# Second routing of a four-layer attention and expert kernel: three waits of the sending engine for its own sends

### What does this kernel compute?

```python
def _moe_forward(x, w_g, c_fc, c_proj):
    B, T, D = x.shape                      # 4, 512, 128
    N = B * T
    xf = x.reshape(N, D)
    logits = xf @ w_g
    topv, topi = jax.lax.top_k(logits, TOP_K)          # TOP_K = 2
    ...
    capacity = int(TOP_K * CAP_FACTOR * N / N_EXP)     # 1.25 * 2 * 2048 / 8 = 640
    ...
    mask = jax.nn.one_hot(jnp.swapaxes(topi, 0, 1), N_EXP, dtype=jnp.int32)
    rank = jnp.cumsum(mask.reshape(TOP_K * N, N_EXP), axis=0).reshape(TOP_K, N, N_EXP) - 1
    mask = mask * (rank < capacity)
    rank_sel = jnp.sum(mask * rank, axis=-1)
    ...
    exp_batches = jnp.einsum('nec,nd->ecd', sec_mask, xf)
    h = jax.nn.gelu(jnp.einsum('ecd,edh->ech', exp_batches, c_fc), approximate=False)
    exp_out = jnp.einsum('ech,ehd->ecd', h, c_proj)
    out = jnp.einsum('nec,ecd->nd', cb, exp_out)
```

### What does the change do?

Behind the eighth and the sixteenth send of the first choices, and behind the eighth send of the second choices, POOL waits until the semaphore `sent` shows that all that it has sent so far has landed. The number, order and content of the sends stay the same, as does the wait for all 32. `sent` has also counted two earlier gathers (the 32 that `SENT` holds beyond the 32 sends of 16 each).

```diff
@@ place("m2"), in stage(t) @@
                     pool.wait_ge(idx_ready, 4 * k + t + 1)
                     for c in range(C * t, C * t + C):
                         send(name, c)
+                    if t % 2:
+                        pool.wait_ge(sent, SENT - 16 * 2 * B * C + 16 * C * (t + 1))
                 return stage
...
             wavefront(make, SEQ2)
             pool.wait_ge(idx_ready, 2 * B + 1)
             for j in range(B * C, 2 * B * C):
+                if j == B * C + 8:
+                    pool.wait_ge(sent, SENT - 16 * 8)
                 send("m2", j)
             pool.wait_ge(sent, SENT)
             by_heads("L3")
```

### Where does the old version spend its time?

The page is one execution under the profiler, slowest core; times in us unless marked ns, Lnnn a source line. Parts: engine busy times, 40 slices in busy tenths (PEclk is TensorE's granted clock), DMA queues, the critical chain, the costliest instruction groups (busy, mean ns, idle before and its releaser), DMA issues.

```text
span 648.4 us, 8941 instructions
## 1 busy us (share of the span) xinstructions
PE 514.3 (79%) x3168; PEld 394.2 (61%) x3168; DVE 354.4 (55%) x1142; ACT 227.9 (35%) x435; POOL 246.6 (38%) x363
## 2 busy tenths in 40 slices
PE   3787893779589557795778969994599678999997
PEld 3543472668276333445567949994253376999997
DVE  4669528643886541489864124532874963333334
ACT  3541632223135410422333215440146143444441
POOL 4841777354425010284337743665380160000000
PEclk9789897559757987996657979998689957999999
DMA  8998600110840017800001123210900000000002
GB/s 285 331 149 177 240 2 16 50 34 24 272 142 2 0 33 196 253 7 0 2 17 50 51 71 80 60 40 26 251 2 1 0 2 0 1 1 2 2 1 65
DMA packets 63052, 47.57 MB, mean 73 GB/s; under 512 B 6150, under 2 KB 54869, under 8 KB 62880
## 3 DMA queue, kind: packets, MB, share of 16 engines
q1 hardware_dynamic: 59920, 41.54, 23.9%
q0 software_dynamic: 2656, 4.88, 2.4%
q10 hardware_dynamic: 432, 0.59, 0.3%
HBM read 34.75 MB, written 12.82 MB: 73 GB/s over the span
## 4 chain that ended last, share of the span: by engine, by line
PE 57%; DVE 22%; POOL 8%; issue 6%; DMA 3%; ACT 3%; POOLq 0%; ACTq 0%; DVEq 0%; SPq 0%
PE ps L1119 9%; PE ps L1078 6%; DVE st L1435 4%; POOL tok L2055 4%; PE ps L970 4%; PE ps L971 3%; PE ps L972 3%; DVE rz L1522 3%; PE ps L639 3%; PE ps L750 3%; PE ps L693 2%; PE ps L816 2%; PE ps L683 2%; PE ps L651 2%; DVE x L1802 2%
## 5 line engine op out<-in xcount | busy, mean ns | idle before, releaser
L1819 DVE SCALAR_TENSOR_TENSOR x<-ps,gate,x 128x128 f32<-128x128 f32 x128 | 36.1, 345 | 62.7 <-PE ps L1119 62.7
L1119 PEld LDWEIGHTS ps<-moe_w,big 128*128 128x128 f32 x512 | 63.1, 196 | 4.2 <-issue 1.8
L639 PE MATMUL ps<-con,xn 128*128 128x128 f32 x144 | 34.8, 388 | 38.4 <-DVE xn L1451 33.0
L1358 ACT ACTIVATE big<-ps,col 128x512 f32<-128x512 f32 x64 | 44.0, 688 | 58.8 <-PE ps L972 58.5
L1119 PE MATMUL ps<-moe_w,big 128*128 128x128 f32 x512 | 63.6, 279 | 0.3 <-DVE x L1810 0.3
L2131 POOL DMA_INDIRECT res<-qT,dest x43 | 42.0, 977 | 46.7 <-DVE qT L1794 39.4
L1293 ACT ACTIVATE xn<-x,negmean,rstd 128x128 f32<-128x128 f32 x56 | 24.6, 485 | 99.6 <-POOL negmean L1951 99.6
L1946 POOL TENSOR_SCALAR rstd<-mv 128x4 f32<-128x4 f32 x44 | 10.4, 237 | 121.1 <-DVE mv L1438 120.1
L639 PEld LDWEIGHTS ps<-con,xn 128*128 128x128 f32 x144 | 23.9, 200 | 50.8 <-DVE xn L1451 50.5
L1949 POOL TENSOR_TENSOR rstd<-rstd,half 128x4 f32<-128x4 f32 x44 | 46.0, 1044 | 0.0
L1522 DVE RECIPROCAL rz<-ps 128x512 f32<-128x512 f32 x12 | 40.2, 3346 | 9.6 <-PE ps L769 9.4
(11 more groups left out here) (316 smaller groups left out, 1186.3 us busy)
## 6 DMA issues: line engine op xcount, KB each, us to landing
ring<-in_ew SPq DMA_DIRECT2D x20, 256.0 KB, 5.1
moe_w<-in_m0w SPq DMA_DIRECT2D x16, 256.0 KB, 6.1
moe_w<-in_m2w SPq DMA_DIRECT2D x16, 256.0 KB, 5.6
big<-res SPq DMA_DIRECT2D x12, 256.0 KB, 4.4
tok<-zero SPq DMA_DIRECT2D x1, 2580.0 KB, 27.4
big<-tok SPq DMA_DIRECT2D x7, 322.5 KB, 3.2
res<-zero SPq DMA_DIRECT2D x1, 2048.0 KB, 28.4
moe_w<-in_ew SPq DMA_DIRECT2D x8, 256.0 KB, 5.7
```

Of the source, the lines that this page charges most:

```text
L639: last = nc.tensor.transpose(ps[2 * t][:, cols(c)], from_, ident)
L1119: last = mm(ps[7 - i % 2][:, cols(c)], big[:, f, i % B, cols(c)], w[:, e, F + P * f:F + P * f + P], start=f == 0, stop=f == FC - 1)
L1358: A(big[:, f, i % B, :], ps[(i * FC + f) % 6][:, :], fn, bias=V(bias, e * FC + f)).then_inc(h_act, 1)
```

### How fast was the old version?

| | before |
|---|---|
| time, median of 3 executions | 649.96 us (649.6 to 651.3) |
| time of the profiled execution | 650.18 us |
| span of the profile | 648.4 us |
| PE busy | 514.3 us (79%) |
| DVE busy | 354.4 us (55%) |
| POOL busy | 246.6 us (38%) |
| ACT busy | 227.9 us (35%) |
| the 32 sends (L2055): busy, mean | 31.4 us, 980 ns |
| the 32 sends (L2055): idle just before them | 18.1 us |

### What was predicted before the run?

The prediction took POOL's back-to-back sends to bound the kernel. Three stops of 1.75 us added 5.2 us, with nothing back, for 655.1 us, range 653.3 to 656.8 us.

### What happened to the run time?

New time over old: 1.0086, so slower.

| | before | after |
|---|---|---|
| time, median of 10 executions | 650.63 us (649.5 to 651.76) | 656.05 us (655.01 to 657.62) |
| time of the profiled execution | 650.18 us | 655.14 us |
| span of the profile | 648.4 us | 653.3 us |
| the 32 sends: idle just before them | 18.1 us | 23.6 us |

The ratio is 1.0086, with a 95% interval of 1.0072 to 1.0099: slower by 0.9%, 5.4 us by the medians.

A forecast was written before the change was run, and what follows sets the result against it.

The forecast's parts named there:

- That the sends bound the kernel here: POOL's 32 sends: back to back, 1.27 us from start to start, no slack, PE going on just behind the last landing.
- The price of a stop: At each added wait on POOL: landing 2.25 plus wake-up 0.77 minus usual step 1.27, so 1.75 us.
- The 0.77 us: POOL's waking and preparing of the next send, taken from an indirect DMA that waited for DVE's copy: 0.77 us.
- Nothing comes back: Sends and later clock: no queue for a pause to drain, landings staying at median 2.3 us, so nothing regained.
- That everything behind the last landing is shifted as a block: PE after the sends: idle some 5 us longer, but already back at granted clock 0.56, so little more lost.
- The sum: Whole kernel: three stops of 1.75 us, 5.2 us all on the chain, giving 655.1 us.

### Why was the prediction right, and where a step of it was off?

**The main cause.** POOL's chain of 32 sends sets when the experts' table is complete, and there is no slack in it. Each of the three waits makes POOL stand until the last send has landed (2.3 us after its start) and then prepare the next one (0.76 us), in place of a step of 1.28 us. In the trace the three steps are 3.05, 3.50 and 3.11 us, 5.8 us more than usual; the time from the first send to PE's restart grew from 42.17 to 47.92 us, and the kernel took 656.05 us against 650.63.

**That the sends bound the kernel here** was right. 29 of the 32 had waited for nothing but the engine itself, and whatever was added between them reached PE's restart in full: it came 1.63, 1.71, 5.75 and 13.13 us later after the first send with three waits that leave out the last send, with one stop, three stops and seven stops.

**The price of a stop** was put at 2.25 + 0.77 - 1.27 = 1.75 us. Measured were 1.77, 2.22 and 1.83 us here, and 1.80 us on average with seven stops (1.88 with what three slower sends added). The 2.22 us had a send of 1.31 us ahead of it, where 0.97 is usual. The parts were separated as well. With the same three waits, but for sends landed long ago, the kernel took 649.46 us beside 649.96 us of the kernel before, and no step was longer: neither the instruction nor the wake-up costs anything if the wait is already met. With waits for all but the last send the steps were 1.96, 1.78 and 1.77 us, where 2.25 + 0.77 us from the start of the seventh send give 1.75 us; the first is 0.2 us above it. The 0.77 us had been borrowed from another scatter that waited for DVE, and it was the same when a landing ended the wait.

The Trainium skill, "DMA: Bandwidth & Descriptors", section "Anatomy of one DMA — SWDGE (gpsimd) path", gives such a transfer a fixed 2.0 us, most of it the receipt of the write, and says that semaphore waits are done on the issuing sequencer before dispatch. The trace agrees with the size, a median landing of 2.3 us after the send's start, and with the place of the wait, for the preparation began only behind the landing; how the 2.3 us divide, no run here shows.

**Nothing comes back** was right. With a pause behind each four sends the median send took 971 ns and the median landing 2.3 us, as without pauses. Nor did the clock of the expert stage gain: in the 60 us from its first matmul the granted clock was 0.97 before and after.

**That everything behind the last landing is shifted as a block** was the step that was off. The argument was that PE already comes back at the low clock, so that little more can be lost. It comes back at the low clock (granted clock 0.50, 1.2 GHz) in both, but how long the clock stays low after that differs. Before, the level of 0.50 ended 2.7 us after PE's restart, inside the nine filler matmuls that PE runs behind its wait, which took 3.44 us and were nearly hidden by the 3.3 us in which the first rows of the table come back. With three stops it ended 3.7 us after the restart, the fillers took 3.92 us, and the experts began 0.48 us later than the block shift gives. With one stop alone it ended 4.4 us after it, and the loss was 0.82 us. With seven stops, and an idle PE for 17.64 us, it ended 3.2 us after it, and the loss was only 0.25 us. So it is not the length of the idle time that counts but where the restart falls against the changes of the clock. Shown by removal, in one trace each: with more fillers ahead of the wait the clock stayed at 1.00, and one stop then cost 1.65 us from the first send to the experts, about the POOL part alone, where it had cost 1.71 + 0.82 us. By the medians of the whole kernel that stop cost 1.4 us and not 4.0, though the 1.4 is uncertain by more than 1 us.

The Trainium skill, "TensorE: Matmul & The Clock Gate", section "What's actually happening", calls the gate's activity window free-running, so that the moment of the change depends on where in it the first matmul lands. That the low level ended 2.7, 3.2, 3.7 and 4.4 us after the restart, in no order of the idle time, agrees with it.

**The sum** was 5.2 us, for 655.1 us from a base of 649.96. The trace has 5.75 us on the sends, 0.48 us on the fillers and 0.28 us later, 6.5 us from the first send on. The profiled execution began its sends 1.6 us earlier than the one before, at the same instructions, which is scatter and brings the span to +4.9 us. The medians of ten executions differ by 5.4 us. That the sum comes within 0.2 us of this is partly luck: against the 6.5 us of the trace it is 1.3 us short, 0.55 of it on the stops, 0.48 on the fillers and 0.28 later.

**What stays open.** From the experts to the end, the kernels with stops took 0.28 to 0.66 us longer than the kernel before, and with the clock held up to the experts one stop still left 1.1 us there. A kernel whose waits were all met had 0.31 us as well. A cost of the stops and the scatter of single traces can't be told apart there. Most of the 1.1 us lies in two stretches of layer 3, in which both kernels run the same instructions, and in both the clock was lower in the kernel with the stop: 88 to 94 us behind the first matmul of the experts the granted clock was 0.57 with the stop and 0.70 without, 130 to 170 us behind it 0.62 and 0.66. So the same cause, work that falls differently against the changes of the clock, is likely there too, but no run tested it.

### What carries over to other kernels?

A wait for one's own last DMA in a stream of back-to-back issues that bounds the kernel cost landing plus preparation minus one step here, about 1.8 us with a step of 1.28 us, times the number of such waits. A wait for transfers that had landed long before cost nothing, so a limit on sends in flight can be free if it trails by a few sends: four was enough here, one was not. When work moves by a few microseconds past an idle PE, allow some tenths of a microsecond to one for where its restart falls against the clock, even if it comes back at the low level both times.

### What did the runs show of the hardware that was not expected?

- PE idle for 6.20 us lost more behind its restart (0.82 us) than PE idle for 17.64 us (0.25 us).
- 16 more filler matmuls, which held the granted clock at 1.00 through PE's wait, gained nothing: the nine fillers went from 3.44 to 2.12 us, and PE waited 1.15 us for the load that had been hidden behind them (650.20 us, and 650.56 us for the kernel before in the same comparison).
